# Two streams of a four-layer kernel: steps cut into sections, and an order of the sections for each engine

### What is the reference?

```python
# attention: indexer scores, 64 local keys + 32 others, latent keys and values
I = jnp.einsum('bths,h->bts', jax.nn.relu(jnp.einsum('bthd,bsd->bths', q_i, k_i)), idx_w)
I = jnp.where(local[None], jnp.inf, I); I = jnp.where(causal[None], -jnp.inf, I)
_, idx = jax.lax.top_k(I, kk)                                    # kk = 96
key_c = (c_kv @ W_uk)[bi, idx]; value = (c_kv @ W_uv)[bi, idx]
key_r = _pope((x @ W_kr)[bi, idx], angles_k)                     # rotated by rank
attn = softmax((q_c . key_c + q_r . key_r) * scale); out = (attn @ value) @ W_out
# experts: top 4 of 16 by sigmoid scores
y = sum_e comb[:, e] * (silu_and_mul(xt @ w13_e.T) @ w2_e.T) + shared
# scan: conv, silu, then per channel and state
state = dA_t * state + dBu_t; y_t = sum_n state * C_t; y = (y + u * D) * silu(z)
# top-1 experts: softmax gate, slots by cumsum, capacity C = T / E
out = gate * (exp_in @ W[e].T + b[e])
x = layernorm(x + attention(x)); x = layernorm(x + experts(x))
x = layernorm(x + scan(x));      x = layernorm(x + top1(x))
```

### Which lines change?

Sections and orders.

Steps get inner cuts (`yield PART`) ahead of most waits for another engine. What lies between two cuts is a section. Helpers with a cut in them become generators and are called by `yield from`. `both` and the fixed lag are no longer what orders the two streams: each engine has a tuple `ORDER[...]`, and takes so many sections of the first stream, so many of the second, and so on. The order within a stream on one engine, the instructions, the tiles and the semaphores stay. The starts of the streams on TensorE and ScalarE are also counted in sections (`begun` falls away).

```diff
-        def idle(steps):
-            for _ in range(steps):
-                yield
+        def phase(steps):
+            for part in steps:
+                if part is not PART:
+                    return
+                yield PART
+            yield END
         def both(first, second):
             while True:
-                ended = [next(g, "end") == "end" for g in (first, second)]
-                if all(ended):
+                ended = 0
+                for steps in (first, second):
+                    for part in phase(steps):
+                        if part is END:
+                            ended += 1
+                        else:
+                            yield PART
+                    yield PART
+                if ended == 2:
                     return
                 yield
-        def streams(first_keys, keys, tiles, merges, rest, begun=0):
+        def streams(order, first_keys, keys, tiles, merges, rest):
...
             def first():
-                yield from idle(begun)
                 yield from first_keys
...
             def second():
-                yield from idle(LAG)
                 yield from keys(1)
...
-            for _ in both(first(), second()):
-                pass
+            turns = first(), second()
+            for k, sections in enumerate(order):
+                for _ in range(sections):
+                    next(turns[k % 2], END)
...
                         for kt in range(i + 1):
                             n = round_of(i, c, kt)
+                            yield PART
                             pe.wait_ge(oh_ok.sem, oh_ok.at(b, n + 1))
...
                     def turned(c):
+                        yield PART
                         dve.wait_ge(g_sb.sem, g_sb.at(b, 4 * i + c + 1))
...
                     for c in range(4):
-                        onehots(c)
+                        yield from onehots(c)
                         if c >= 1:
-                            turned(c - 1)
+                            yield from turned(c - 1)
                         yield
...
                     if n >= 2:
+                        yield PART
                         dve.wait_ge(ysum.sem, ysum.at(b, 2 * (n - 1)))
...
-LAG = 7
+PART, END = "part", "end"
+ORDER = {
+    "sync": (
+        7, 7, 11, 11, 16, 16, 16, 16, 16, 16, 32, 6, 5, 3, 11, 25, 16, 1, 1, 1, 4, 5, 11, 7, 1, 2, 20, 2, 11,
...
+    "tensor": (
+        2, 2, 1, 1, 1, 2, 2, 4, 5, 1, 4, 1, 4, 1, 6, 1, 2, 3, 2, 3, 1, 3, 1, 2, 2, 4, 1, 3, 2, 3, 2, 2, 6, 1,
...
+    "vector": (
+        3, 3, 2, 1, 6, 5, 1, 2, 7, 1, 8, 3, 5, 4, 3, 3, 1, 6, 2, 5, 1, 2, 3, 3, 11, 1, 11, 3, 3, 7, 2, 4, 1,
...
```

More of the change, by code:

```diff
@@ L452, in attention @@
                 for _ in range(NT * TILE_PHASES - 1):
-                    next(tile_phases)
+                    yield from phase(tile_phases)
                     yield
@@ L607, in sync_program @@
             sp.dma_start(W[:, later:], w128[:, later:]).then_inc(s_later, 16)
-            streams(keys(0), keys, tiles, merges, rest)
+            streams(ORDER["sync"], keys(0), keys, tiles, merges, rest)
             sp.wait_ge(out_stored.sem, out_stored.at(B - 1, 1))
@@ L766, in tiles @@
                     yield
-                    local_turn(0)
+                    yield from local_turn(0)
                     local_scores(1)
                     yield
-                    local_out(0)
+                    yield from local_out(0)
                     if i >= 1:
-                        merge_turn(b, i - 1)
-                    local_turn(1)
-                    local_rows(0)
+                        yield from merge_turn(b, i - 1)
+                    yield from local_turn(1)
+                    yield from local_rows(0)
                     yield
@@ L801, in tiles @@
                     if i >= 1:
-                        merge_out(b, i - 1)
-                    local_out(1)
+                        yield from merge_out(b, i - 1)
+                    yield from local_out(1)
                     if i < NT - 1:
@@ L806, in tiles @@
                             index_scores(i + 1, h, h)
-                    local_rows(1)
+                    yield from local_rows(1)
                     yield
@@ L811, in tiles @@
                     for c in range(4):
-                        pick(c)
+                        yield from pick(c)
                         if c == 0 and i < NT - 1:
                             for h in range(2, 4):
+                                yield PART
                                 pe.wait_ge(ix_relu.sem, ix_relu.at(b, 4 * i + 3 + h))
@@ L856, in merges @@
                     pe.wait_ge(proj_sb.sem, proj_sb.at(following[b], 3))
-                merge_turn(b, NT - 1)
-                merge_out(b, NT - 1)
+                yield from merge_turn(b, NT - 1)
+                yield from merge_out(b, NT - 1)
                 yield
@@ L976, in top1_out @@
                        start=True, stop=True).then_inc(e_ps.sem, e_ps.up(b))
-                top1_out(0)
-                top1_out(1)
+                yield from top1_out(0)
+                yield from top1_out(1)
+                yield PART
                 pe.wait_ge(mk_ok.sem, mk_ok.at(b, 1))
@@ L1000, in rest @@
                 yield
-                top1_out(2)
+                yield from top1_out(2)
                 yield
                 for u in range(3, 6):
-                    top1_out(u)
+                    yield from top1_out(u)
                 yield
                 for u in range(6, 8):
-                    top1_out(u)
+                    yield from top1_out(u)
                 yield
@@ L1014, in tensor_program @@
             first_keys = keys(0)
-            next(first_keys)
+            for _ in phase(first_keys):
+                pass
             pe.wait_ge(s_load, 48)
@@ L1024, in tensor_program @@
             m.then_inc(s_setp, 1)
-            next(first_keys)
+            for _ in phase(first_keys):
+                pass
             pe.wait_ge(set_v.sem, set_v.at("setup", SET_VEC))
             pe.wait_ge(s_seta, 3)
-            streams(first_keys, keys, tiles, merges, rest, begun=2)
+            streams(ORDER["tensor"], first_keys, keys, tiles, merges, rest)
         def scalar_program(act):
@@ L1075, in tiles @@
                         for h in range(NIH):
-                            index_relu(0, h, h)
+                            yield from index_relu(0, h, h)
+                    yield PART
                     act.wait_ge(q_ps.sem, q_ps.at(b, i + 1))
@@ L1123, in local_keys @@
                         A(own.PLT2[:, :, :].rearrange("p a c -> p (a c)"), own.bank[1][:, :], ACT.Copy).then_inc(pt_sb.sem, pt_sb.up(b))
-                    local_probs(0)
+                    yield from local_probs(0)
                     yield
-                    local_keys(0)
-                    local_probs(1)
+                    yield from local_keys(0)
+                    yield from local_probs(1)
                     yield
@@ L1131, in tiles @@
                     if i >= 1:
+                        yield PART
                         act.wait_ge(oT_ps.sem, oT_ps.at(b, i))
                         A(own.OT[:, :, :].rearrange("p a c -> p (a c)"), own.bank[3][:, 0:256], ACT.Copy).then_inc(oT_sb.sem, oT_sb.up(b))
-                    local_keys(1)
+                    yield from local_keys(1)
                     yield
                     def spread_query():
+                        yield PART
                         act.wait_ge(qt_ok.sem, qt_ok.at(b, i + 1))
@@ L1146, in tiles @@
                     if not spread_by_dve(b, i):
-                        spread_query()
+                        yield from spread_query()
                     if i < NT - 1:
                         for h in range(2):
-                            index_relu(i + 1, h, h)
+                            yield from index_relu(i + 1, h, h)
                     yield
@@ L1156, in tiles @@
                             for h in range(2, 4):
-                                index_relu(i + 1, h, h - 2)
+                                yield from index_relu(i + 1, h, h - 2)
+                        yield PART
                         act.wait_ge(oh_used.sem, oh_used.at(b, round_of(i, c + 1, 0)))
@@ L1297, in rest @@
                         if n >= 2:
+                            if j == 0:
+                                yield PART
                             act.wait_ge(scan_ok.sem, scan_ok.at(b, n - 1))
@@ L1335, in scalar_program @@
             act.preload_act_table_set("natural_log_exp_and_others")
-            next(first_keys)
+            for _ in phase(first_keys):
+                pass
             act.wait_ge(set_v.sem, set_v.at("setup", SET_VEC))
-            streams(first_keys, keys, tiles, merges, rest, begun=2)
+            streams(ORDER["scalar"], first_keys, keys, tiles, merges, rest)
         def gpsimd_program(pool):
@@ L1381, in gpsimd_program @@
             pool.wait_ge(s_seta, 3)
```

(39 more changed lines are left out.)

11 lines of the change are left out of this document (added), and 31 rows, old and new, of the table ORDER.

### What does the profiler show before the change?

The page is one execution under the profiler, slowest core; times in us unless marked ns, Lnnn a source line. Parts: engine busy times, 40 slices in busy tenths (PEclk is TensorE's granted clock), DMA queues, the critical chain, the costliest instruction groups (busy, mean ns, idle before and its releaser), DMA issues.

```text
span 1395.5 us, 29228 instructions
## 1 busy us (share of the span) xinstructions
PE 893.8 (64%) x11808; PEld 552.5 (40%) x11808; DVE 1001.3 (72%) x2274; ACT 584.5 (42%) x1299; POOL 45.1 (3%) x40
## 2 busy tenths in 40 slices
PE   4765666766767876457666585547657843656665
PEld 2444445555554543324444353424434422212322
DVE  5355565666447674999758476599957659999985
ACT  3543344433434648243232566535215884531200
POOL 0000000000000100000000110000001210000000
PEclk8677878788878887689856798758968976667786
DMA  4111110111012112043010401214203211532300
GB/s 145 31 34 38 41 48 10 36 37 41 11 40 60 43 44 67 20 114 88 10 31 9 100 3 39 64 42 118 66 5 69 62 62 45 153 74 61 91 8 8
DMA packets 85078, 72.20 MB, mean 52 GB/s; under 512 B 24784, under 2 KB 63696, under 8 KB 84752
## 3 DMA queue, kind: packets, MB, share of 16 engines
q1 hardware_dynamic: 84944, 70.34, 19.4%
HBM read 66.51 MB, written 3.80 MB: 50 GB/s over the span
## 4 chain that ended last, share of the span: by engine, by line
DVE 23%; PE 11%; issue 7%; ACT 7%; DMA 2%; SPq 1%; DVEq 0%; POOL 0%; ACTq 0%; POOLq 0%
DVE SG L1806 5%; DVE Y L1893 2%; DVE XP L1813 2%; DVE CV L1813 2%; PE bank L616 2%; DVE big L1797 1%; SPq L553 1%; PE bank L900 1%; PE bank L794 1%; DVE big L1784 1%; PE bank L975 1%; PE bank L949 1%; DVE stats L1651 1%; PE bank L890 1%; ACT SG L1214 1%
## 5 line engine op out<-in xcount | busy, mean ns | idle before, releaser
L794 PE MATMUL bank<-onehot,tparts 128*32 128x256 bf16 x3840 | 152.0, 325 | 90.3 <-DVE onehot L1590 90.3
L794 PEld LDWEIGHTS bank<-onehot,tparts 128*32 128x32 bf16 x3840 | 121.7, 114 | 132.4 <-issue 120.2
L1299 ACT ACTIVATE big<-DEL,Aneg 128x512 f32<-128x512 f32 x128 | 84.9, 713 | 170.9 <-DVE SG L1806 141.0
L1806 DVE TENSOR_TENSOR_SCAN SG<-big 128x512 f32<-128x512 f32 x128 | 149.3, 1208 | 1.5
L949 PE MATMUL bank<-XP,CO 128*128 128x512 f32 x128 | 89.4, 836 | 50.6 <-DVE XP L1813 50.5
L949 PE MATMUL bank<-CV,CO 128*128 128x512 f32 x128 | 81.4, 770 | 45.7 <-DVE CV L1813 45.7
L1543 DVE TENSOR_REDUCE ml<-bank 128x2 f32<-128x384 f32 (+1 forms) x64 | 33.8, 569 | 101.8 <-PE bank L730 58.8
L1161 ACT ACTIVATE GT<-bank 128x256 f32<-128x256 f32 x64 | 24.6, 384 | 159.6 <-PE bank L794 159.4
L828 PE MATMUL bank<-GT,QBD 128*32 128x32 f32 x3072 | 60.2, 214 | 45.7 <-DVE G L1600 33.6
L1590 DVE TENSOR_SCALAR onehot<-ib,CO 128x1024 bf16<-128x1024 f16 x160 | 74.4, 507 | 17.1 <-PE bank L794 15.6
L1106 ACT ACTIVATE relu_s<-bank,nml 128x192 f32<-128x192 f32 (+1 forms) x128 | 53.0, 426 | 69.7 <-DVE nml L1548 69.7
(11 more groups left out here) (288 smaller groups left out, 1840.8 us busy)
## 6 DMA issues: line engine op xcount, KB each, us to landing
BC<-bc_rows SPq DMA_DIRECT2D x128, 256.0 KB, 4.3
ib<-idx_rows SPq DMA_DIRECT2D x64, 256.0 KB, 4.2
rows_bounce<-RO SPq DMA_DIRECT2D x256, 8.5 KB
big<-comb_rows SPq DMA_DIRECT2D x16, 256.0 KB, 5.1
big<-comb_rows SPq DMA_DIRECT2D x8, 512.0 KB, 8.0
W<-w SPq DMA_DIRECT2D x1, 2818.0 KB, 15.3
RB<-rows_bounce SPq DMA_DIRECT2D x16, 136.0 KB, 2.2
X<-x SPq DMA_DIRECT2D x4, 256.0 KB, 2.9
```

The source lines that it names most:

```text
L794: m = mm(own.bank[3 - c % 2][32 * bb:32 * bb + 32, 256 * kind:256 * kind + 256], own.tparts[:, kt, part, 32 * kind:32 * kind + 32], onehot ...
L1299: A(own.dA[:, n % 2, j, :], own.DEL[:, j, :], ACT.Exp, scale=Aneg[:, j, n:n + 1]).then_inc(dA_ok.sem, dA_ok.up(b))
L1806: m = dve.tensor_tensor_scan(own.hs[:, j, :], own.dA[:, n % 2, j, :], own.dBu[:, n % 2, j, :], 0.0, ALU.mult, ALU.add)
```

### How fast was the old version?

| | before |
|---|---|
| time, median of 3 runs (lowest to highest) | 1397.21 us (1394.69 to 1399.96) |
| profiled execution: its time, its span | 1397.32 us, 1395.5 us |
| PE busy | 893.8 us (64%) |
| PE weight loads busy (overlap PE) | 552.5 us (40%) |
| DVE busy | 1001.3 us (72%) |
| ACT busy | 584.5 us (42%) |
| POOL busy | 45.1 us (3%) |
| TensorE clock granted, mean | 0.783 of full speed |

### Did it help?

Run time went down by 8.6%.

The changed kernel takes 1276.91 us (median of 4 runs, 1274.06 to 1282.89) against 1397.2 us: a ratio of 0.9144, with a 95% interval of 0.9107 to 0.9181, or 120 us less.

The account below looks back on a forecast made before the run. The prediction took no engine to bound the whole kernel; VectorE, the busiest, was idle 394 of 1395.5 us. Its terms, 77 + 15 - 10 = 82 us off 1397, gave 1315 us, range 1235 to 1395.

Parts of the forecast that it names:

- Faster, since each engine stands in waits of one stream while the other has work: Whole kernel: cuts let each engine run the other stream's ready sections at waits; chance 0.83 for faster by over 0.5%.
- A third of VectorE's idle time in the first 560 us, 77 us: First 560 us, attention beside attention: a third of VectorE's 230 us idle time removed, 77 us; TensorE from 66% to 76%.
- An eighth of it in the second stretch, 15 us: Second 560 us, attention beside scan and experts: about an eighth of VectorE's 125 us idle time removed, 15 us.
- Nothing in the tail and 10 us given back: Tail, VectorE idle 39 us: nothing gained; 10 us given back for orders that fit one place badly.
- The way to the other side: Whole kernel: ill-fitting fixed orders add 39 us to VectorE's idle time, no gain, 1436 us; slower by over 0.5%: 0.12.

### Why was the prediction right, and which terms were off?

The main cause of the 120 us: an engine that would have stood in a wait of one stream has a ready section of the other stream in that place. VectorE, the busiest engine, carries out the same 2,274 instructions in nearly the same busy time (1001 and 1007 us), and its idle time falls from 394 to 274 us. The cuts or the orders alone didn't do it: with the engines' own orders kept but the steps whole the kernel took 1398.28 us in one placement of the steps and 1484.42 us in another, beside 1399.98 us before, and with the sections kept but taken simply in turn after the first stage (up to the end of sequence 1's attention, in which both streams are attention) it took 1469.15 us. An order made anew for whole steps wasn't measured, so how much of the gain needs the cuts stays open. Whole steps in one common order, at the changed kernel's pace between the streams (held to 16 steps behind the first stage), took 1442.79 us, so it isn't the pairing of the streams' steps alone.

- **Faster, since each engine stands in waits of one stream while the other has work: right.** VectorE's wait for local scores fell from 101.6 to 28.3 us, and TensorE's for one-hots from 90.3 to 21.0 us. These two waits don't measure the gain, though: with the engines' own orders and whole steps they fell to 41.6 and 55.8 us, and the kernel was no faster, since VectorE's idle time had moved to other waits (such as that for ScalarE's copies of picked latents, 53.0 us there and 15.1 before). It is the idle time as a whole that fell in the changed kernel, and there it stayed at 395 us. The Trainium skill says (Trainium Architecture — The Big Picture, Inside one NeuronCore) that each engine has an instruction stream of its own and that engines are synchronised only through semaphores. This case fits it: with the same instructions and semaphores, and another order on each engine, the kernel took 1276.91 us instead of 1397.2.
- **A third of VectorE's idle time in the first 560 us, 77 us: right in size, by a share that was chosen.** The stretches below are cut at the same points of the work, near 560 and 1120 us of the kernel before: where VectorE adds sequence 2's second attention tile, and where it ends the third of the four sequences' convolutions. A row has the stretch and its length, the busy us and instructions of TensorE, its weight loads, VectorE, ScalarE and GpSimd, then the granted clock and the transfers' share and GB/s. Before:

```profile
0.00:540.70 540.70, 355.85 (x6753) 253.81 (x6753) 322.49 (x954) 242.60 (x632) 12.77 (x15) 0.80 0.16 43
540.70:1120.50 579.80, 384.69 (x4727) 235.15 (x4719) 443.23 (x965) 251.57 (x526) 26.35 (x21) 0.80 0.22 54
1120.50:1395.50 275.00, 153.24 (x336) 63.57 (x336) 235.54 (x357) 90.34 (x142) 5.99 (x4) 0.70 0.23 64
```

After:

```profile
0.00:450.30 450.30, 332.34 (x6709) 238.55 (x6709) 308.03 (x927) 226.18 (x607) 10.96 (x14) 0.83 0.20 51
450.30:977.30 527.00, 355.25 (x4661) 211.36 (x4659) 429.22 (x900) 249.95 (x518) 25.03 (x18) 0.81 0.23 55
977.30:1281.10 303.80, 181.54 (x440) 78.08 (x440) 269.89 (x450) 108.91 (x176) 17.16 (x8) 0.73 0.26 66
```

In the first stretch VectorE's idle time (length less the third busy column) fell from 540.7 - 322.5 = 218 to 450.3 - 308.0 = 142 us, by 76. TensorE's share there went from 66% to 332.3 / 450.3 = 74%; 76% was forecast. The third was worked out from no row, so that it came within 1 us is luck. And the forecast took all of the first 560 us for attention beside attention. That ends at 423.7 us, and 71 of the 76 us come from before it; behind it the experts' work runs beside attention.
- **An eighth of it in the second stretch, 15 us: the term that was most off.** Its idle time fell from 137 to 98 us, by 39, more than double. 24 of them come up to the end of sequence 3's attention.
- **Nothing in the tail and 10 us given back: off the same way.** Behind that point the idle time fell from 39 to 34 us, by 6. The stretch did grow, from 275 to 304 us, but with 34 us more of VectorE's work in it (270 against 236 us); no loss shows. The three terms were forecast as 77 + 15 - 10 = 82 us and measured as 75.9 + 38.8 + 5.6 = 120.3 us of idle time. That put the forecast of 1315 us 38 us too high, 24 of them by the second stretch and 16 by the tail.
- **The way to the other side (fixed orders that don't fit add waits, 1436 us): real, but not here.** It is what happens where an order doesn't fit when the sections are ready: taken in turn after the first stage they made the kernel take 1469.15 us, and whole steps put where their first section stood 1484.42 us. An order also lost part of its gain from another state. With lockstep (whole steps in turn, as before) in the first stage and the new orders only after it, the kernel took 1370.11 us, 28 us less than before, while the same orders after their own first stage are worth 1335.36 - 1276.91 = 58 us.
- **Where the gain arises.** With the new orders only up to the end of sequence 1's attention and lockstep from there, the kernel took 1335.36 us, beside 1398.05 us for the kernel before, timed with it: 63 of the 120 us come from the stage in which both streams are attention, and they last. The other 58 us (1335.36 - 1276.91) come from the stages behind it.
- **TensorE's clock** went from 0.80 of full speed granted in the first stage to 0.84. It isn't the main cause. With whole steps in the engines' own orders it was 0.82 there, TensorE was busy 270.9 us instead of 265.0, and the stage took 418.6 us instead of 366.8. Over the whole span TensorE's busy time fell by 893.8 - 869.1 = 25 us, and no run says how much of that is on the path.

### What carries over to other kernels?

Where two independent streams share engines that work in the order written, and the busiest engine is far from full (here 72%), the idle time can be had without less work: look up which wait of one stream holds ready work of the other, cut the program just there, and write each engine's order by what is ready when. The Trainium skill names the search for the gaps and the semaphores behind them (Perfetto Trace Analysis, Optimization Strategy); here the gaps so found came to 120 us less idle time in an engine whose busy time hardly changed. Judge the result by the idle time as a whole, since single waits can shrink and the idle time only move. Sections simply taken in turn, another lag with whole steps and these orders with whole steps each cost more than they brought here, or brought next to nothing. An order lost more than half of its gain when the state ahead of it was another; that it has to be made again when durations change is to be expected, but no run shows it.

### What did the runs show that wasn't expected?

- Taking sections of two streams in turn after the first stage, which looks like the fairest mix, made the kernel 4.9% slower than whole steps in lockstep, with TensorE's wait for one-hots at 99.7 us (90.3 in lockstep).
- The placement of whole steps within the same orders decides over 86 us: 1398.28 us with the step where its last section stood, 1484.42 us where its first stood.
- In the changed kernel's first stage TensorE did more matmuls in less busy time, 5,929 in 265.0 us (45 ns each) against 5,506 in 271.4 us (49 ns each), with the granted clock at 0.84 against 0.80. The picking matmuls alone, all of one shape, took 73.1 us for 2,016 against 80.2 us for 1,920, which is 36 and 42 ns each. That is 13% less, more than the 5% of the mean clock; what makes the rest, no run says.
